# Four maxima of each step and the shift's transfer move into the opening part of a decoder layer's cross-attention loop

### Which function is being tuned?

```python
x = x + attn(layernorm(x))                       # 16 heads of 8 over the heads of each row, weights and rows quantised
x = x + xattn(layernorm(x), ctx, mask)           # cross-attention to 1500 context rows, per batch:
    # Q = q @ Wq + bq ; K, V = split(ctx @ Wkv + bkv)      16 heads of 8
    # out = softmax(where(mask, -inf, Q K^T / sqrt(8))) V ; out @ Wo + bo
x = x + moe(layernorm(x))                        # 8 experts, top 2, silu(x Wg) * (x Wu) Wd, F = 448
```

### What does the change do?

Four of the 24 maxima stand in slot 0. M stands first there, R after V0 and on ScalarE's queue instead of SyncE's. The context load, which item C issued in slot 0 for batch w+3, is item D in slot 2, for batch w+4. The pieces of the chunk chain lie in other steps and slots, mostly one to a slot. The computation is the same.

```diff
 BASE = [
-    "C E V0 V1 M R V2 T0 O T1 T2 A + K0 B",
+    "M E V0 R m V1 m V2 T0 O T1 m T2 A m + K0 B",
     "m m K1",
-    "m m K2 S0",
-    "m m P0",
-    "m m S1",
+    "m m K2 S0 D",
+    "m P0 m",
+    "m S1",
     "m m",
-    "m m m S2",
-    "m m P1",
-    "m m m",
+    "m m S2",
+    "m P1",
+    "m m",
     "m m",
     "m m",
     "m m",
     ""]
 CHAIN = {
-    -9: {2: "a0", 4: "a1 pa", 5: "a2", 7: "a3", 9: "a4", 10: "a5", 11: "gX"},
-    -6: {2: "gq_0", 7: "w0_0", 9: "w1_0"},
-    -5: {0: "s1_0 s2_0 s3_0", 1: "x_0", 6: "gq_1 y0_0 y1_0", 7: "y2_0", 8: "y3_0", 10: "w0_1", 11: "w1_1"},
-    -4: {0: "o0_0 o1_0 st_0", 5: "s1_1", 7: "s2_1", 9: "s3_1", 10: "x_1 y0_1", 11: "y1_1 y2_1 y3_1"},
-    -3: {0: "o0_1 o1_1 st_1", 4: "ld", 6: "q0", 7: "q1 pq", 9: "q2", 10: "q3", 11: "gY"},
-    -2: {0: "gW l0 pl", 1: "l1", 2: "gN", 3: "gQ", 4: "sp0", 5: "sp1 qc"}}
+    -8: {6: "a0", 7: "a1 pa", 9: "a2", 10: "a3", 11: "a4", 12: "a5"},
+    -7: {1: "gX", 4: "gq_0", 7: "w0_0", 8: "w1_0", 9: "gq_1"},
+    -6: {0: "s1_0", 2: "s2_0", 4: "s3_0", 5: "x_0", 6: "y0_0", 7: "y1_0", 8: "y2_0", 9: "y3_0", 10: "w0_1", 11: "w1_1"},
+    -5: {0: "o0_0", 2: "o1_0 st_0", 4: "s1_1", 6: "s2_1", 8: "s3_1", 10: "x_1", 11: "y0_1 y1_1", 12: "y2_1 y3_1"},
+    -4: {0: "o0_1", 2: "o1_1 st_1", 8: "ld"},
+    -3: {2: "q0", 3: "q1 pq", 5: "q2", 6: "q3", 9: "gY", 11: "gW", 12: "l0 pl"},
+    -2: {1: "l1", 3: "gN", 5: "gQ", 7: "sp0", 8: "sp1 qc"}}
...
             def item(kind, w, i):
                 if kind == "C":
-                    if w == -2:
-                        load_ctx(0)
-                        start_copies()
-                        load_ctx(1)
-                    else:
-
-                        sp.wait_ge(ctxT_ready, (w + 2) * G)
-                        load_ctx(w + 3)
+                    load_ctx(0)
+                    start_copies()
+                    load_ctx(1)
+                elif kind == "D":
+
+                    sp.wait_ge(ctxT_ready, (w + 3) * G)
+                    load_ctx(w + 4)
...
-                elif kind == "R":
-
-                    sp.wait_ge(shift_ready, w + 1)
-                    c = CHUNK_OF[w // 2]
-                    at = (w - 2 * CHUNKS[c][0]) * S
-                    for k in range(2):
-                        sp.dma_start(Qs[SHIFT_ROW + k:128:SIDE, c % 2, :, at:at + S], shift[:, k, :]
-                                     ).then_inc(shift_in, 16)
...
+                elif kind == "R":
+
+                    act.wait_ge(shift_ready, w + 1)
+                    c = CHUNK_OF[w // 2]
+                    at = (w - 2 * CHUNKS[c][0]) * S
+                    for k in range(2):
+                        nc.scalar.dma_start(Qs[SHIFT_ROW + k:128:SIDE, c % 2, :, at:at + S], shift[:, k, :]
+                                     ).then_inc(shift_in, 16)
```

More of the change, by code:

```diff
@@ L87 @@
 RINGED = ("T", "K", "V", "m", "M", "O", "A", "gX", "gq", "gY", "gW", "gN", "gQ", "Y", "RT", "RL", "RM")
-PER_STEP = set("CVTKSPEBOARMWm")
+PER_STEP = set("CDVTKSPEBOARMWm")
 MAXIMA = [(g, u) for g in range(G) for u in range(MT)]
 BASE = [
-    "C E V0 V1 M R V2 T0 O T1 T2 A + K0 B",
+    "M E V0 R m V1 m V2 T0 O T1 m T2 A m + K0 B",
     "m m K1",
-    "m m K2 S0",
-    "m m P0",
-    "m m S1",
+    "m m K2 S0 D",
+    "m P0 m",
+    "m S1",
     "m m",
-    "m m m S2",
-    "m m P1",
-    "m m m",
+    "m m S2",
+    "m P1",
+    "m m",
     "m m",
@@ L105 @@
     ""]
-LEAD = 0
 CHAIN = {
[6 rows of a table removed]
-CHAIN_3 = {
-    -6: {2: "a0", 3: "a1 pa", 4: "a2", 5: "a3", 6: "a4", 7: "a5", 8: "gX", 9: "gq_0", 10: "w0_0", 11: "w1_0"}}
[7 rows of a table added]
+CHAIN_3 = {
[5 rows of a table added]
 FIRST = {
[1 row of a table removed]
[1 row of a table added]
         "a2.1 a3.1 y3.0_0 y0.0_0 y1.0_0 y2.0_0 P0 S0 S1 S2 P1 a4.1 a5.1 gX.1 o0.0_0 o1.0_0 st.0_0 ld.0 gq.1_0 a0.2 a1.2 "
         "pa.2 a2.2 w0.1_0 w1.1_0 a3.2 a4.2",
[1 row of a table removed]
[1 row of a table added]
         "qc.0 y0.1_0 y1.1_0 y2.1_0 a5.2 y3.1_0 P0 S1 S2 P1 gX.2 gq.2_0 o0.1_0 m m m m m m m m o1.1_0 st.1_0 m m m m m m m m "
@@ L145, in wanted @@
         return 0 <= w + 2 < B
-    if kind == "C":
-        return w + 3 < B
+    if kind == "D":
+        return w + 4 < B
     if kind in ("m", "V"):
@@ L184, in plan @@
                 rel = w - 2 * CHUNKS[c][0]
-                table = CHAIN_3 if c == 3 and rel <= -6 else CHAIN
+                table = CHAIN_3 if c == 3 else CHAIN
                 chained += [named(name, c) for name in table.get(rel, {}).get(k, "").split()]
@@ L197, in plan @@
                 items.append((head.rstrip("0123456789"), (int(head[-1]), int(u)) if u else (int(head[-1]),)))
-            elif name[0] in "CVTKSPEBOARMW":
+            elif name[0] in "CDVTKSPEBOARMW":
                 if wanted(name[0], w):
```

### What does the profiler show before the change?

One profiled execution on the slowest core, in us unless ns is written; L12 is line 12 of the kernel. 1 busy time (PEld: TensorE's weight loads), 2 busy tenths in 40 slices (PEclk: granted clock), 3 DMA queues, 4 the chain that ended last, 5 costly groups with the idle time before them and its releaser, 6 DMA issues.

```text
span 1392.1 us, 38206 instructions
## 1 busy us (share of the span) xinstructions
PE 1054.5 (76%) x16211; PEld 648.3 (47%) x16211; DVE 868.0 (62%) x1817; ACT 660.3 (47%) x1007; POOL 584.3 (42%) x544
## 2 busy tenths in 40 slices
PE   2355788887788787977797788778887977369883
PEld 1222444444444454544454545444454545248763
DVE  3877667776677677766776777567776745412122
ACT  3204545564546554654465546446555654223331
POOL 2645325543254325432543355236422650245561
PEclk9656778798879898988898989889889997579996
DMA  8443234353335333533353335335535330044553
GB/s 151 114 96 76 68 82 112 80 127 83 88 82 131 90 96 79 128 92 85 82 128 92 92 86 123 80 91 131 128 83 132 84 77 7 15 119 131 137 135 99
DMA packets 112027, 136.06 MB, mean 98 GB/s; under 512 B 52562, under 2 KB 81586, under 8 KB 111858
## 3 DMA queue, kind: packets, MB, share of 16 engines
q1 hardware_dynamic: 104786, 128.60, 38.7%
q0 software_dynamic: 3712, 4.66, 1.7%
q10 hardware_dynamic: 3360, 0.37, 0.3%
HBM read 47.81 MB, written 5.96 MB: 39 GB/s over the span
## 4 chain that ended last, share of the span: by engine, by line
PE 37%; DVE 29%; DMA 11%; issue 8%; ACT 7%; SPq 4%; POOL 3%; ACTq 1%; POOLq 0%; DVEq 0%
DVE mthird L1405 13%; PE PS L885 8%; PE PS L925 7%; PE PS L943 5%; PE PS L918 5%; PE PS L868 3%; ACT probs L723 3%; DMA g<-scr_ctx 3%; DMA Qs<-shift 3%; ACT kpart L748 2%; DMA xs<-scr_norm,listed 2%; PE PS L1067 2%; PE PS L909 2%; PE PS L1078 1%; DVE cx L1217 1%
## 5 line engine op out<-in xcount | busy, mean ns | idle before, releaser
L1405 DVE TENSOR_REDUCE mthird<-PS 120x1 f32<-120x500 f32 x768 | 471.9, 670 | 147.3 <-PE PS L943 144.7
L723 ACT ACTIVATE probs<-PS 125x896 f32<-125x896 f32 x384 | 347.7, 919 | 220.7 <-PE PS L868 220.2
L943 PE MATMUL PS<-Kst,Qs 62*56 62x500 bf16 x1536 | 230.7, 457 | 90.3 <-DVE mthird L1405 77.9
L885 PE MATMUL PS<-probs,V 125*17 125x112 f32 x6144 | 264.7, 300 | 44.6 <-ACT probs L723 41.7
L885 PEld LDWEIGHTS PS<-probs,V 125*17 125x17 f32 x6144 | 146.2, 107 | 182.1 <-issue 95.8
L625 POOL TENSOR_TENSOR K<-K,kpart 128x512 f32<-128x512 f32 x96 | 112.9, 1176 | 247.9 <-ACT kpart L748 247.9
L868 PE MATMUL PS<-Qs,Kst 64*128 64x56 bf16 x6144 | 158.6, 195 | 23.9 <-DMA Qs<-shift 23.0
L868 PEld LDWEIGHTS PS<-Qs,Kst 64*128 64x128 bf16 x6144 | 116.1, 99 | 122.3 <-issue 78.1
L943 PEld LDWEIGHTS PS<-Kst,Qs 62*56 62x56 bf16 x1536 | 57.2, 105 | 161.0 <-DVE mthird L1405 132.4
L435 POOL TENSOR_TENSOR prod<-pe_,qkv 112x512 f32<-112x512 f32 x61 | 89.9, 1507 | 97.6 <-ACT pe_ L805 97.6
L918 PE MATMUL PS<-ctxT,Wk 128*128 128x512 f32 x192 | 114.8, 683 | 16.8 <-ACT kpart L748 14.6
(11 more groups left out here) (208 smaller groups left out, 1139.7 us busy)
## 6 DMA issues: line engine op xcount, KB each, us to landing
Kst<-kpart SPq DMA_DIRECT2D x192, 384.0 KB
cbuf<-ctx SPq DMA_DIRECT2D x32, 750.0 KB
wg<-w_gate SPq DMA_DIRECT2D x21, 224.0 KB, 2.6
wu<-w_up SPq DMA_DIRECT2D x21, 224.0 KB, 3.3
wd<-w_down SPq DMA_DIRECT2D x21, 224.0 KB, 4.0
Qs<-qpart SPq DMA_DIRECT2D x42, 56.0 KB, 2.0
Kst<-ones SPq DMA_DIRECT2D x6, 384.0 KB
back<-scr_pair SPq DMA_DIRECT2D x8, 224.0 KB, 3.7
```

The lines of the kernel that those rows point to most:

```text
L723: nc.scalar.activation(probs[:, kt % 2], PS[0:KP, 2 * (kt % 2):2 * (kt % 2) + 2, 0:4 * PC], ACT.Exp, scale=SCALE).then_inc(probs_ready, 1)
L885: last = nc.tensor.matmul(PS[32 * c:32 * c + VC, 4, r * PC:(r + 1) * PC], V[:, b % 2, kt, j, :], pr[:, j * PC:(j + 1) * PC], start=(kt == ...
L943: last = nc.tensor.matmul(bk[a * SIDE:a * SIDE + S, 0:GK].rearrange("q (k p) -> q k p", p=KP), Qs[side, c % 2, j, at:at + S], Kst[side, n ...
L1405: v.tensor_reduce(mthird[:, u, g:g + 1], bk[0:MP, 0:GK], AX.X, ALU.max).then_inc(max_taken, 1)
```

### How fast was the old version?

| what | value |
|---|---|
| median of 3 runs | 1398.1 us (1398.01 to 1402.47) |
| the profiled execution's own time | 1393.86 us |
| its span | 1392.1 us |
| PE busy | 1054.5 us (76%) |
| DVE busy | 868.0 us (62%) |
| ACT busy | 660.3 us (47%) |
| POOL busy | 584.3 us (42%) |
| maxima, L1405 DVE, x768 | 471.9 us busy, 670 ns each |
| exponentials, L723 ACT, x384 | 347.7 us busy, 919 ns each |
| chain that ended last | PE 37%, DVE 29%, DMA 11%, issue 8%, ACT 7% |
| mean granted TensorE clock | 0.837 |

### What was predicted before the run?

The prediction took TensorE's waits, for VectorE's maxima and the shift's transfer, to bound each step more than TensorE's own work. It summed 1398 - 40 - 50 + 20 = 1328 us and predicted 1330 us, 1285 to 1385.

### Faster or slower?

New time over old: 1.0126, so slower.

The changed kernel took 1416.26 us (median of 11 runs), the kernel before 1398.01 us (median of 11 runs on the same chip). The ratio of the means is 1.0126, with a 95% interval of 1.0093 to 1.0159: slower, where faster was forecast. The profiled execution took 1412.58 us, with a span of 1410.8 us and a mean granted clock of 0.856.

A forecast was written before the change was run, and what follows sets the result against it.

The forecast's parts named there:

- 3 us at each of seven chunk starts: First maxima at step heads: stack copies come behind six query copies before each new chunk, charged 3 us at seven starts.
- counter-case: First maximum of every step: late stack stalls TensorE 4 us, 31 times, 124 against 90 saved, about 1430 us; slower 0.12.
- the 83 us of the four maxima's reductions: Slots to opening: four maxima, 2.7 us a step, leave where VectorE paces; 50 us net of 83 and the spreading.
- as much again: Head of the step: M waiting for the last maxima, and ScalarE's two issues, charged the same as the chunk starts.
- the sum took 20: Charges against the change: chunk starts, M's wait and ScalarE's issues together, entered as about 20 us more.
- 40 us for the shift's transfer: Shift on ScalarE's queue, computed ahead of V0 and V1: about 40 of 55 us of waiting saved.

### Why the kernel became slower

**The main cause.** Four of the 24 maxima now stand in the opening part of each step, between the matmuls that make the next values and keys. With those four put back into the slots and the rest of the change kept, the kernel took 0.9713 of the time before (1360.91 us); with them in the opening it takes 1.0126 (1416.26 us). Moving them costs 4.1 points, about 58 us. It has two parts.

**The larger part: the stack is not there yet.** The first maxima of a step read the stack Kst, and in the opening they ask for it before its last transfer has landed. The prediction charged 3 us at each of seven chunk starts for this, 21 us, and named as its counter-case a stall of 4 us in each of 31 steps. The trace has the stall in nine steps, 22.9 us in all, of which two stalls of 8.02 and 8.19 us are 16.2. So the charge had the right size, but by luck: only one of the nine stands at a chunk start, in the first opening behind the query copies of a new chunk. With the four maxima fed from the stack of the batch before, in the same program order, TensorE waited for the stack once, 2.9 us, and the kernel took 0.9868 (1384.63 us), 2.6 points or 36 us less. So the stall cost more than its own length. In the openings TensorE idled 27.2 us less, and did as much work in 15.6 us less, with a granted clock of 0.88 there and not 0.81; the slots took 7.1 us more. Of the idle time 3.6 us may have been a wait for the new chunk's queries, which this kernel moves too. Before the stall of 8.02 us eight of the values' matmuls took 1.14 us, behind it eight of the same kind took 2.07 us: the clock had fallen from its upper level (2.4 GHz) to its lower one (1.2 GHz) while TensorE stood. The Trainium skill, "TensorE: Matmul & The Clock Gate", section "Part 1: The HAM clock gate", says that a gate lets through a part of the clock's pulses by how busy the array has lately been. By that rule such a wait is paid twice, and the trace agrees, 2.07 against 1.14 us.

**The smaller part: the opening is TensorE's.** The prediction took VectorE to be idle in the opening and counted the 83 us of the four maxima's reductions (0.67 us each, 31 steps) as leaving the path, 50 us net with the spreading of the chunk chain. This is the step that failed. It left out that a maximum is also two matmuls, and that in the opening TensorE is the engine with no slack: before the change it was busy 205.4 of 230.6 us there, and 632.7 of 786.7 us in the slots. With the stall gone the kernel was still about 1.5 points above the one with all maxima in the slots (0.9868 against 0.9713). With the four at the very end of the opening, where the stack cost only 6.8 us, the kernel took 0.9851 (1378.05 us), still 1.4 points, by the medians 17 us, above it. In the profiled executions its openings were 52.1 us longer, 42.0 us of that the maxima's own matmuls, and its slots 45.5 us shorter; that leaves 6.6 us and not 17, since the profiled execution was the fastest of its four. So the move is at best a swap: 83 us of VectorE's time bought 44 to 51 us of slots in every kernel tried, and the openings charged at least 49 us for it. The term that was forecast as a gain of 50 us, spreading included, is a loss of about 58 us for the maxima alone.

**The sum.** The prediction charged 3 us at seven chunk starts for the stack "and as much again" for M, which turns the last maxima into the shift, now stands at the head of the step and waits there for them. That makes 42 us, but the sum took 20. The waits came to 22.9 and 18.0 us. With 42 us the forecast would have been 1350 us, still 66 us short. The counter-case, about 1430 us, lies near the measured 1416.26 by luck: it had 124 us of stall where 22.9 were measured, and it counted the move of the maxima as a gain.

**The other gains were there.** The prediction counted 40 us for the shift's transfer, out of 55.2 us of waiting. There were not 40 to save: the 55.2 us are 32.1 us of idle weight loads and 23.0 us of idle matmuls, and the two overlap. The matmuls' wait for the shift went from 23.0 to 0.9 us, and to 2.9 us with the maxima back in the slots. VectorE's wait for the load of the attention rows fell too, from 20.6 us in seven waits to 4.3 us in one. But with the maxima back in the slots the openings were as long as before the change (233.6 against 230.6 us): M at the head of the step waits for the last maxima's row, 17.9 us over 30 openings, which takes most of that gain back, and the clock there was 0.87, not 0.90. In the kernel with no moved maxima the gain came from the slots, 37.8 us, where the pieces of the chain now stand mostly one by one. So the total without the maxima, 40 us, equals the 40 us forecast for the shift's transfer, but by luck, since it came from another place. How these 40 us divide between the chain, the context load and the shift's queue was not tried.

**M's wait is not priced.** Moving M alone behind V1 gave 0.9 points (ratio 1.0032), with the stack's wait up from 22.9 to 29.8 us, so M's part is at least about that. With M and the first two maxima behind V1 the kernel took 0.9804 (1372.49 us), less than with the maxima fed from the old stack, though 16.2 us of stall were left. The two waits at the head do not simply add up, and no run took both away with the four maxima kept in the opening.

**The new order alone is not to blame.** The kernel before with only the four maxima moved took 1.0151: openings 68.5 us longer, slots 47.0 us shorter. The same swap loses on the old chain.

### What carries over to other kernels?

Before moving work into the gap of one engine, ask which engine paces that stretch and what the work asks of it: an idle VectorE is no slack if each piece also needs TensorE. Before moving a consumer to an earlier place, look up when its data lands, step by step and not on the mean; here nine steps of 30 were enough, and two of them made most of the stall. A stall of TensorE costs its length and then the slower clock behind it, so undo one part at a time and compare the busy time of the same instructions too.

### What was not expected of the hardware?

The stack's last transfer is the smallest, one row of the mask, 48 KB. In the nine late steps it took from 5.54 to 17.28 us from its issue to the moment TensorE could go on. In the longest of these, from 218.50 to 235.79 us, the transfer engines were far from full for most of the time. The view by window of the changed kernel (window, its length, busy us of PE, PEld, DVE, ACT and POOL, clock, share of the 16 transfer engines, GB/s):

```profile
220.00:224.00 4.00, 4.00 (x103) 2.17 (x92) 2.23 (x4) 2.69 (x4) 3.90 (x2) 0.70 0.93 182
224.00:228.00 4.00, 2.83 (x46) 1.80 (x42) 2.22 (x7) 1.71 (x4) 0.75 (x1) 1.00 0.33 102
228.00:232.00 4.00, 0.00 (x0) 0.00 (x0) 0.00 (x0) 0.52 (x1) 0.00 (x0) 0.65 0.21 58
232.00:236.00 4.00, 0.08 (x2) 0.11 (x2) 0.00 (x0) 0.00 (x0) 0.00 (x0) 0.50 0.08 18
```

The last window has a share of 0.08, which is 1.3 of 16 engines, at 18 GB/s, while all else stands; in the window before it, 0.21, it is 3.4 engines. The Trainium skill, "DMA: Bandwidth & Descriptors", section "Rules for kernel authors", says that a transfer whose outermost dimension is small, such as a leading broadcast of c copies, is confined to at most c engines. The mask's copy has an outermost dimension of 2, and the trace agrees with the rule in that window. No run here gave it another shape, so that it is the cause of the late stack stays an argument.

There is a rival in the change itself. The context load, 750 KB, now leaves ahead of the stack's copies, in this step right ahead of them. SyncE's queue in the changed kernel:

```profile
209.12 0.49 SPq L467 DMA_DIRECT2D cbuf<-ctx  x1
209.71 8.75 SPq L511 DMA_DIRECT2D Kst<-kpart  x6
218.50 0.55 SPq L518 DMA_DIRECT2D Kst<-scr_mask  x1
```

In the kernel before with the maxima alone moved, where the load still goes out behind them, the mask's row of the same step was issued at 211.20 us, and the first maximum started at 220.51 us without a wait, 9.31 us later and not 17.42. No run put the load back alone. The stall of 8.19 us has another ground: there the mask's row was issued at 1155.43 us, 3.9 us after the opening had begun, and the other kernel has a stall of 8.02 us in its last opening too. What makes the stack late is thus open; that its lateness is dear is shown.

The clock also moved the other way round than the total: the mean granted clock rose from 0.837 to 0.856 and the kernel was slower. The slots' clock rose from 0.85 to 0.92, the openings' fell from 0.90 to 0.81, and the mean over the span hides the second.
